# A fused language-model tower: the attention stream ordered by chunks of queries, heads inside

### What is the reference?

```python
q = (x @ Wq + bq).reshape(b, t, h, e)
k = (x @ Wk + bk).reshape(b, t, h, e)
v = (x @ Wv + bv).reshape(b, t, h, e)
scores = einsum('bihe,bjhe->bhij', q, k) / sqrt(e)
scores = where(j >= i, -inf, scores)          # strictly causal
scores = where(i == 0, 0.0, scores)
att = where(i == 0, 0.0, softmax(scores))
out = einsum('bhij,bjhe->bihe', att, v).reshape(b, t, h * e)
return out @ Wu + bu
```

### Which lines change?

Units are ordered chunk by chunk with the eight heads inside. The query buffers become a ring of eight units, and a query projection makes 128 rows, those of two heads, at once; ScalarE and VectorE take the two halves apart. The schedule of the score blocks for the maxima is worked out backwards from when each unit begins, 0.9 of a step apart. The gather of the tree's results signals by chunk, and the layernorm, the split into high and low part (now by ScalarE and VectorE instead of GpSimd) and the turn into keys run by chunk. Chunks 0 to 2 are treated ahead of the stream, mixed with the first two units' maxima; the last chunk is normalised at step 3 of the stream and turned at step 9. The number of steps, their sizes and their arithmetic stay.

```diff
-        s_res = [sem(f"results_gathered_{h}") for h in range(2)]
+        s_res = [sem(f"results_gathered_{c}") for c in range(NCH)]
...
-        q1 = qk[:, 0]
+        QR = 8
+        q1 = qk[:, 0].rearrange("p s (r n) -> p (s r) n", n=BANK)
         k1 = qk[:, 1, 0]
-        q2 = qk[:, 2]
+        q2 = qk[:, 2].rearrange("p s (r n) -> p (s r) n", n=BANK)
...
-        UNITS = [(h, ic) for h in range(NH) for ic in range(NCH)]
+
+        UNITS = [(h, ic) for ic in range(NCH) for h in range(NH)]
         NU = len(UNITS)
         FIRST = [sum(4 * (ic + 1) for _, ic in UNITS[:n]) for n in range(NU + 1)]
         STEPS = [(n, k) for n, (_, ic) in enumerate(UNITS) for k in range(4 * (ic + 1))]
-        NS_ALL, HEAD = len(STEPS), FIRST[NCH]
+        NS_ALL = len(STEPS)
 
         LAG_V = 4
 
 
-        max_at, turn_at, proj_at, prep_at = {}, {}, {}, {}
-        for n, (h, ic) in enumerate(UNITS):
-            nk = 4 * (ic + 1)
+        due, t = {}, float(NS_ALL)
+        for n in reversed(range(NU)):
+            for kk in reversed(range(4 * (UNITS[n][1] + 1))):
+                t = min(t - 0.9, FIRST[n] - 5 - (4 * (UNITS[n][1] + 1) - 1 - kk))
+                due[n, kk] = max(int(t) if t >= 0 else -1, -1)
+        max_at, turn_at, proj_at = {}, {}, {}
+        for n in range(NU):
+            nk = 4 * (UNITS[n][1] + 1)
             for kk in range(nk):
-                if n:
-                    if h:
-                        t = HEAD * (h - 1) + 22 + (FIRST[n] - HEAD * h + kk) * 38 // HEAD
-                    else:
-                        t = FIRST[n - 1] + kk * (3, 6, 9)[ic - 1] // nk
-                    max_at.setdefault(t, []).append((n, kk))
-            if n:
-                turn_at[t + (2 if h else 1)] = n
-            proj_at[FIRST[n + 1] + LAG_V + 2] = n
-            if h:
-                prep_at[HEAD * (h - 1) + (17, 20, 23, 30)[ic]] = n
+                max_at.setdefault(due[n, kk], []).append((n, kk))
+            turn_at.setdefault(due[n, nk - 1] + 3 if due[n, nk - 1] >= 0 else -1, []).append(n)
+        for n in range(NU):
+            t = FIRST[n + 1] + LAG_V + 2
+            proj_at[t + (t in turn_at)] = n
+
+        LAST_LN = 3
+        KEYS_AT = FIRST[1] + LAG_V + 1
+        gaps = [FIRST[a] + LAG_V + 1 + (UNITS[a][1] > 0) for a in range(2, NU)]
+        prep_at, prep_bank = {0: 2, 2: 3}, {0: 5, 1: 6, 2: 5, 3: 5}
+        for m in range(4, NU // 2):
+            at = max(t for t in gaps if t <= max(due[2 * m, 0] - 5, gaps[0]) and t not in prep_at)
+            assert at >= FIRST[2 * m - 6] and at < due[2 * m, 0]
+            prep_at[at] = m
+            prep_bank[m] = 5 + STEPS[at - LAG_V][0] % 2
         ot_at = {FIRST[n + 1] + LAG_V - 1: n for n in range(NU)}
...
-            def queries(u):
-                h, c = UNITS[u]
-                cs = slice(c * BANK, (c + 1) * BANK)
-                pool.wait_ge(s_qh, u + 1)
-                pool.tensor_copy(q2[0:E, h % 2, cs], q1[0:E, h % 2, cs]).then_inc(s_qc, 1)
-                pool.wait_ge(s_qc, u + 1)
+            def queries(n):
+                pool.wait_ge(s_qh, n + 1)
+                pool.tensor_copy(q2[0:E, n % QR, :], q1[0:E, n % QR, :]).then_inc(s_qc, 1)
+                pool.wait_ge(s_qc, n + 1)
...
-            for h, tiles in enumerate(HALVES):
-                pool.wait_ge(s_xn, 4 + h)
-                xv, vv = xn[:, tiles, 0:E - 1], vx[:, tiles, :]
-                st.did(pool.tensor_copy(vv[:, :, 0:E - 1], xv))
-                st.after()
-                pool.tensor_tensor(vv[:, :, E:2 * E - 1], xv, vv[:, :, 0:E - 1].bitcast(F32), ALU.subtract).then_inc(s_vh, 1)
-                pool.wait_ge(s_vh, h + 1)
-            for c in range(NCH):
-                queries(c)
             for g in range(NS_ALL):
                 exp_lo(g)
                 if g - 1 in prep_at:
-                    queries(prep_at[g - 1])
+                    queries(2 * prep_at[g - 1])
+                    queries(2 * prep_at[g - 1] + 1)
...
-            for c in range(NT):
-                if c % HT == 0:
-                    pe.wait_ge(s_vh, c // HT + 1)
-                if c == 3 * TPC:
-                    pe.wait_ge(s_aql, 1)
-                last = pe.transpose(ps[:, c // TPC, (c % TPC) * P:(c % TPC + 1) * P], vx[:, c, :].bitcast(F32), ident[:, :])
-                if c % TPC == TPC - 1:
-                    last.then_inc(s_xtp, 1)
-
-            def prep(u, bank):
-
-                h, c = UNITS[u]
-                cs, hs = slice(c * BANK, (c + 1) * BANK), slice(h * E, (h + 1) * E)
-                if u >= NCH:
-
-                    pe.wait_ge(s_ot, STEPS[step][0])
-                    pe.wait_ge(s_ql, u)
-                elif u >= 2:
-                    pe.wait_ge(s_ql, u - 1)
-                pe.matmul(ps[0:E, bank, :], aqk[:, hs], k1[:, cs], start=True, stop=False)
-                pe.matmul(ps[0:E, bank, :], aqk[0:E, hs], k2[0:E, cs], start=False, stop=True).then_inc(s_qkp, 1)
+            def turn_keys(c, bank):
+                pe.wait_ge(s_vh, c + 1)
+                for r in range(TPC):
+                    m = pe.transpose(ps[:, bank, r * P:(r + 1) * P], vx[:, c * TPC + r, :].bitcast(F32), ident[:, :])
+                m.then_inc(s_xtp, 1)
+
+            def prep(m):
+
+                h, c = UNITS[2 * m]
+                cs, hs, bank = slice(c * BANK, (c + 1) * BANK), slice(h * E, (h + 2) * E), prep_bank[m]
+                pe.wait_ge(s_ql, 2 * m)
+                pe.wait_ge(s_ka, 3 * (c + 1))
+                pe.matmul(ps[:, bank, :], aqk[:, hs], k1[:, cs], start=True, stop=False)
+                pe.matmul(ps[:, bank, :], aqk[0:E, hs], k2[0:E, cs], start=False, stop=True).then_inc(s_qkp, 1)
...
+                if n:
+                    pe.wait_ge(s_mr, n)
...
-            pe.wait_ge(s_ka, 2 * NCH)
-            pe.wait_ge(s_kv, NCH)
-            step = -1
-            prep(0, 5)
-            for k in range(4):
-                scores_max(0, k)
-            prep(1, 6)
             pe.wait_ge(s_nir, 1)
             pe.wait_ge(s_vwu, 2)
-            turn_max(0, 0)
-            for c in range(2, NCH):
-                prep(c, 5 + c % 2)
-
-            n_turned, n_projected, n_prepared = 1, 0, NCH
+            turn_keys(0, 3)
+            prep(0)
+            turn_keys(1, 4)
+
+            pe.wait_ge(s_ka, 6)
+            for n, kk in max_at[-1]:
+                if kk == 0 and n == 2:
+                    prep(1)
+                scores_max(n, kk)
+                if kk == 4 * UNITS[n][1] + 3 and n in turn_at[-1]:
+                    turn_max(n, 0)
+
+            pe.wait_ge(s_ql, 4)
+            turn_keys(2, 6)
+            n_turned, n_projected, n_prepared = len(turn_at[-1]), 0, 4
             for step in range(LAST_STEP):
                 for n, kk in max_at.get(step, ()):
                     scores_max(n, kk)
                 if step < NS_ALL:
                     scores_turned(step)
                 if 0 <= step - LAG_V < NS_ALL:
-                    values(step - LAG_V, n_prepared)
+                    values(step - LAG_V, n_prepared, 3 * (4 if step > KEYS_AT else 3))
+                if step == KEYS_AT:
+                    pe.wait_ge(s_ot, STEPS[step - LAG_V][0])
+                    pe.wait_ge(s_ql, n_prepared)
+                    turn_keys(3, 5 + STEPS[step - LAG_V][0] % 2)
                 if step in prep_at:
-                    prep(prep_at[step], 5 + STEPS[step][0] % 2)
-                    n_prepared += 1
-                if step in turn_at:
-                    turn_max(turn_at[step], n_projected)
+                    if step >= LAG_V:
+                        pe.wait_ge(s_ot, STEPS[step - LAG_V][0])
+                    prep(prep_at[step])
+                    n_prepared += 2
...
+            def values_hi(c):
+                tiles = chunk_tiles(c)
+                ln_std(5 + c, tiles)
+                act.wait_ge(s_xn, 4 + c)
+                act.activation(vx[:, tiles, 0:E - 1], xn[:, tiles, 0:E - 1], ACT.Copy).then_inc(s_vhi, 1)
+
+            def keys(c, bank):
                 cs = slice(c * BANK, (c + 1) * BANK)
                 act.wait_ge(s_xtp, 2 * NCH + c + 1)
-                act.activation(k1[0:E, cs], ps[0:E, c, :], ACT.Copy).then_inc(s_ka, 1)
-                act.activation(k2[0:E, cs], ps[E:P, c, :], ACT.Copy).then_inc(s_ka, 1)
+                act.activation(k1[0:E, cs], ps[0:E, bank, :], ACT.Copy).then_inc(s_ka, 1)
+                act.activation(k1[E:P, cs], ps[0:E, bank, :], ACT.Copy).then_inc(s_ka, 1)
+                act.activation(k2[0:E, cs], ps[E:P, bank, :], ACT.Copy).then_inc(s_ka, 1)
+
+            def queries_hi(m):
+                act.wait_ge(s_qkp, m + 1)
+                for j in range(2):
+                    act.activation(q1[0:E, (2 * m + j) % QR, :], ps[j * E:(j + 1) * E, prep_bank[m], :], ACT.Copy)\
+                       .then_inc(s_qh, 1)
+
+            def queries_early(m):
+
+                for n in (2 * m, 2 * m + 1):
+                    act.wait_ge(s_qh, n + 1)
```

(156 more changed lines are left out.)

9 lines of the change are left out of this document (removed).

### What does the profiler show before the change?

The page is one execution under the profiler, slowest core; times in us unless marked ns, Lnnn a source line. Parts: engine busy times, 40 slices in busy tenths (PEclk is TensorE's granted clock), DMA queues, the critical chain, the costliest instruction groups (busy, mean ns, idle before and its releaser), DMA issues.

```text
span 1020.4 us, 13214 instructions
## 1 busy us (share of the span) xinstructions
PE 791.8 (78%) x3959; PEld 551.4 (54%) x3960; DVE 680.5 (67%) x1239; ACT 593.7 (58%) x1162; POOL 635.4 (62%) x586
## 2 busy tenths in 40 slices
PE   1648888742449991799999999999999999349993
PEld 1212222222449981476767777677777676245662
DVE  5368999957476645677667676666666762557776
ACT  3546666622514422466776777767767778238882
POOL 7105666610676616278888888989888889405662
PEclk9968999966669975699999999999999999659997
DMA  4600000056010000000000000000000000000000
GB/s 25 137 0 1 0 1 1 1 95 96 19 56 17 12 18 17 1 1 2 0 2 1 1 1 2 1 1 1 1 1 2 1 1 1 0 0 1 1 1 21
DMA packets 32154, 13.74 MB, mean 13 GB/s; under 512 B 27154, under 2 KB 30359, under 8 KB 32090
## 3 DMA queue, kind: packets, MB, share of 16 engines
q1 hardware_dynamic: 30554, 11.29, 5.6%
q0 software_dynamic: 1536, 1.67, 1.4%
HBM read 9.52 MB, written 3.44 MB: 13 GB/s over the span
## 4 chain that ended last, share of the span: by engine, by line
PE 54%; DVE 19%; POOL 13%; ACT 7%; issue 5%; DMA 1%; POOLq 0%; ACTq 0%; DVEq 0%
POOL arena L647 8%; PE ps L1019 6%; PE ps L1045 5%; PE ps L1064 5%; PE ps L1046 5%; PE ps L948 5%; PE ps L1066 5%; ACT late L1268 3%; PE ps L1155 3%; PE ps L1141 3%; PE ps L1076 2%; POOL plo L722 2%; PE ps L929 2%; DVE mx L1801 2%; POOL late L613 1%
## 5 line engine op out<-in xcount | busy, mean ns | idle before, releaser
L722 POOL TENSOR_TENSOR plo<-arena,phi 128x512 fp32r<-128x512 f32 (+1 forms) x320 | 361.2, 1129 | 68.9 <-ACT arena L1365 32.9
L1801 DVE TENSOR_REDUCE mx<-ps 128x1 f32<-128x512 f32 (+2 forms) x320 | 188.9, 608 | 103.2 <-PE ps L1019 56.5
L1364 ACT ACTIVATE phi<-ps 128x512 fp32r<-128x512 f32 (+1 forms) x320 | 173.2, 541 | 124.5 <-PE ps L1046 76.1
L1365 ACT ACTIVATE arena<-ps 128x512 f32<-128x512 f32 (+1 forms) x320 | 172.7, 540 | 0.0
L647 POOL TENSOR_TENSOR arena<-arena,late 128x512 f32<-128x512 f32 x64 | 81.0, 1267 | 97.0 <-DVE arena L1580 65.4
L1045 PE MATMUL ps<-qk 128*128 128x512 f32 (+1 forms) x320 | 126.2, 394 | 2.0 <-DVE qk L1815 1.9
L1064 PE MATMUL ps<-phi,vx 128*128 128x512 f32 (+1 forms) x320 | 125.5, 392 | 0.0
L1019 PE MATMUL ps<-qk 128*128 128x512 f32 (+2 forms) x320 | 122.5, 398 | 1.4 <-DVE qk L1792 1.4
L1066 PE MATMUL ps<-plo,vx 128*128 128x512 f32 (+1 forms) x320 | 118.6, 371 | 2.6 <-POOL plo L722 2.5
L1046 PE MATMUL ps<-qk 128*128 128x512 f32 (+1 forms) x320 | 117.0, 366 | 0.0
L848 PE MATMUL ps<-arena,ident 128*128 128x512 f32 x128 | 72.0, 645 | 22.1 <-POOL arena L647 22.0
(11 more groups left out here) (343 smaller groups left out, 1556.2 us busy)
## 6 DMA issues: line engine op xcount, KB each, us to landing
w2a_raw<-in_L_ffn_w2s SPq DMA_DIRECT2D x7, 512.0 KB, 8.2
w<-in_L_ffn_w SPq DMA_DIRECT2D x3, 512.0 KB
slots_x<-arena SPq DMA_DIRECT2D x4, 304.0 KB, 3.2
arena<-slots_x SPq DMA_DIRECT2D x1, 912.0 KB, 4.7
w2a_raw<-in_L_ffn_w2s SPq DMA_DIRECT2D x2, 256.0 KB, 5.9
slots_y<-sq SPq DMA_DIRECT2D x4, 128.0 KB, 2.3
slots_y<-xn SPq DMA_DIRECT2D x4, 128.0 KB, 2.4
out_h<-xn SPq DMA_DIRECT2D x1, 512.0 KB, 3.8
```

The source lines that it names most:

```text
L722: pool.tensor_tensor(plo[:, g % RING, lo:BANK], pt[:, g % RING, lo:BANK], phi[:, g % RING, lo:BANK].bitcast(F32), ALU.subtract).then_inc(s ...
L1364: act.activation(phi[:, g % RING, lo:BANK], ps[:, 3 + g % 2, lo:BANK], ACT.Exp)
L1365: act.activation(pt[:, g % RING, lo:BANK], ps[:, 3 + g % 2, lo:BANK], ACT.Exp).then_inc(s_ex, 1)
L1801: dve.tensor_reduce(mx[:, n % 2, r, jc:jc + 1], ps[:, g % 3, 0:w], AX_X, ALU.max).then_inc(s_mxd, 1)
```

### What were the times without the change?

| | us |
|---|---|
| measured, median of three | 1021.89 |
| the profiled execution: its time / its span | 1022.12 / 1020.4 |
| TensorE matmuls busy | 791.8 (78%) |
| VectorE busy | 680.5 (67%) |
| ScalarE busy | 593.7 (58%) |
| GpSimd busy | 635.4 (62%) |
| mean TensorE clock granted, share of full | 0.896 |

### What was predicted before the run?

The prediction took TensorE to set the pace in the attention stream, busy 94.9 of 100 us. Its sum, 1021.9 - 10 - 4 + 7 - 2 (ramp after step 0) + 1.5, gave about 1014 us, between 1002 and 1024.

### Faster or slower?

The edit cost 4.0% of the run time.

The changed kernel takes 1063.2 us (1062.3 to 1064.7) where the kernel before takes 1022.1: ratio 1.040, 95% interval 1.0384 to 1.0417, 41 us slower. The profiled execution took 1062.3 us, its span is 1060.6 us.

The account below looks back on a forecast made before the run.

Parts of the forecast that it names:

- the cost of the short units: Chunk 0, four-step units: 6 us of VectorE each, eight units about 60 us instead of TensorE's 50; 7 us more lost.
- The slower side named in the prediction: Chunk 0: chain from maximum to turned scores not hidden, wider maxima pile up; 75 to 80 us, total 1030 us; slower 0.19.
- A first turned score near 421 us, and 4 us gained ahead of the stream: Ahead of the stream: first chunk no longer waits for the last gather; first turned score near 421 instead of 423.6 us.
- Half of the projections' matmul pairs saved, 8 to 11 us: Query projections: 16 of 32 matmul pairs left; fourteen fewer inside the stream give back 8 to 11 us.
- In chunk 3 both TensorE and GpSimd need 20 us a unit: Chunk 3: with projections both engines need 20 us a unit, so 1 to 2 us of the saving is lost.

### Why was the prediction wrong?

**The main cause.** The prediction said 1014 us, with 1002 to 1024 as range; the kernel took 1063.2 us and the one before 1022.1. The main cause is two small VectorE operations that are issued one step late, together with what the new schedule puts ahead of them. TensorE turns a unit's maxima and projects finished heads into the same PSUM bank, so each of these waits for VectorE to empty the bank of the other. VectorE does both, the copy of the maxima and the head's add, one step late, behind the next step's score maxima and the low parts of the queries. With these two operations moved into their own step, and nothing else, the changed kernel took 1021.7 us: the 41 us are gone, 12.4 of them in chunk 0, 11.7 in chunk 1, 14.0 in chunk 2 and 3.0 in chunk 3. With the copy alone moved it took 1038.8, with the add alone 1037.9. The same two moves in the kernel before gave 1005.0 us; so the late operations cost 17 us in the old schedule and 41 in the new, and the 24 us between are the change's. The other 17 us of its loss remain when both kernels have the two moves (1021.7 against 1005.0), and no single cause of them is shown. In the old schedule a projection followed a turn by one step seven times, and TensorE stood 0.8 us each time, 5.9 us in all. In the new one the turns come every 3.6 steps in the short units against projections every 4, and a projection that would fall on a turn is put one step behind it; by the schedule's formulas nine stand there. So the places are hardly more, but the waits are longer: TensorE stands up to 4.0 us, 17.0 us in all, and another 12.6 us before turns that wait for a head's add, where it was 3.5. In the trace six of these waits, 21.0 of the 29.6 us, have the query preparation of two heads (1.41 us on VectorE, 1.2 on ScalarE) in front of the copy or the add. That this doubled piece is why 17 us became 41 is read from the trace; no run takes it away.

**The step that failed is the cost of the short units, with no term for hand-overs anywhere:** the prediction had a unit of four steps need 6 us of VectorE and as much of TensorE, so the eight units of chunk 0 about 60 us instead of TensorE's 50 (its sum took 7 of these 10 us and shows no row for the other 3), and it put the waits at the shared bank at nothing in every chunk. Chunk 0 took 79.8 us, in which VectorE was busy 42 us, so 5.3 a unit, and TensorE 60, with the clock at its lower level for 42 of the 80 us. The work on VectorE was about right; it was a chain of hand-overs in which both wait, and an amount of work can't show that. Chunks 1 and 2, for which the prediction had no loss at all, lost 25.7 us to the late operations, more than chunk 0. The chain was in the old profile as TensorE's wait before a projection, 0.8 us, seven times, and before turns, 1.6 us as often; it was read as small, and it was not asked what lay between the turn and the copy on VectorE, nor how often the new schedule would put a projection right behind a turn.

**The slower side named in the prediction** had chunk 0 at 75 to 80 us, which is what it took, but priced the whole at 1030 us. It took the chain from maximum to turned scores for the cause, the layernorm, its two table loads and the wider maxima as its load, and held all the loss in chunk 0. That the size of chunk 0 came out is partly luck: TensorE's waits before a unit's first turned scores for VectorE's row of maxima were 1.6 us in all, those for VectorE's reduction of the maxima blocks 5.1, and with the layernorm and the table loads ahead of the stream chunk 0 was 9 us shorter but the stream began 9 us later. Two things were missing: the shared bank, which also costs chunks 1 and 2 (single idle times of 3.3 to 4.5 us at 529, 602 and 707 us), and the clock.

**The clock was not in the sum.** TensorE's idle time in the stream grew by 22 us (27.4 to 49.8), the stream by 41.5. The other 19 us are busy time of TensorE with 32 matmuls fewer, and 68.3 us of the stream ran at 1.2 GHz, before 6.4; so most of the 19 us is put down to matmuls at the lower clock, which is a reading of the trace and was not run by itself. The Trainium skill (TensorE: Matmul & The Clock Gate, Terms) prices that at the low time times (1 - K/N), half of it here; by this the extra 61.9 us would cost 31 us, an estimate. The trace leaves at most 19, since TensorE was partly idle in that time. With unused transposes put into TensorE's waits, on top of the two moves, the clock was low for 19.4 us of the stream instead of 34.2 and the kernel took 1017.2 instead of 1021.7 us.

**A first turned score near 421 us, and 4 us gained ahead of the stream: missed.** It came at 423.5 us, before at 423.6, and counted from the first gather after 44.7 us instead of 45.6: 1 us gained. Gathering by chunk does let the first keys be turned at 393 us instead of 401, but step 0 waits for the third chunk's layernorm and turn, which lie behind ten score blocks, two projections and their low parts. With the last chunk brought ahead too the stream began at 432.6 us and the time stayed at 1062.6.

**Half of the projections' matmul pairs saved, 8 to 11 us: not seen as time.** The matmuls did fall by 32, from 3959 to 3927. But with the late operations moved in both schedules the changed kernel is still 17 us slower than the old one (1021.7 against 1005.0), so whatever this saves is outweighed. It wasn't run by itself.

**In chunk 3 both TensorE and GpSimd need 20 us a unit: held.** Four of the eight units of chunk 3 took 19.6 us each, and chunk 3 as a whole 171.9 us with GpSimd busy 92% of it.

**Open.** Of the 17 us that the late operations don't explain, the order in pairs of heads gives back some 4 (1017.7 us), unused transposes in TensorE's waits 4 to 5 (1017.2 us), and the last chunk ahead of the stream nothing (1024.2 us). With both moves the changed kernel's stream has 13.4 us more idle time of TensorE than the old one's, and four waits with VectorE at the low parts of two heads, one also with the last chunk's layernorm, make 13.3 us. Whether projecting one head at a time would give them back was not run.

### What carries over to other kernels?

When units of work are reordered, ask of each buffer that two producers share how many steps lie between them in the new order, and what the engine that empties it has in its queue ahead of that; here work for two heads at once was the longest piece ahead. The small copy that empties the buffer should be issued where its producer is, before the bulk work of the next step; here this was worth 17 us in a kernel whose TensorE was 95% busy in mid-stream, and 41 us after the reordering. A sum of busy times by engine is a lower bound for a stretch of short units: add the chain of hand-overs, and the clock that falls when TensorE stands.

### What was not expected of the hardware?

- VectorE's copy of a 2 x 512 row from PSUM takes 0.68 us, as much as a 64 x 512 subtraction of the low parts (0.69 us): 2 or 64 partitions made no difference at the same 512 columns.
- Nine idle times of TensorE of 1.1 to 4.5 us in mid-stream were each followed by 3 to 7 us at the lower clock, which began during the idle time or at most 1.4 us after it. 22 us more of idle time went with 41.5 us more of stream.
- The profile shows a wait at the head of a projection as "issue", although its releaser, VectorE's copy of the maxima, ended 0.1 us before.
